# Attention on one core: seven score banks in groups of one and three, outputs and row sums in the eighth, values paused at a chunk's start, copies on VectorE

## The edit

- Scores of a tile go to one bank ("lead", always the same one) and three banks (two sets in turn). ScalarE's two exponentials of a tile have 512 and 1536 columns instead of 1024 and 1024.
- The ring P holds 8 tiles instead of 6.
- O and the row sums share the eighth bank ("both"). Values of a chunk begin in its iteration 3; iterations 0, 1 and 2 hold the row-sum groups of the chunk before. From iteration 3 on a tile's values are issued in whole or in column halves, two halves per iteration and three in iterations 9, 10, 17, 18, 25 and 26.
- VectorE copies O and L. The row sums of a chunk wait for O's copy, the next chunk's values for L's copy.
- VectorE has one accumulator and 23 adds a chunk (24 before); DMAs add 7 tiles (6 before); the last tile is multiplied by ones straight from P.

```diff
-RING = 6
-NBUF = 3
+RING = 8
 LAG = 2
-SUM_D = [4, 9, 14, 19, 23, 27]
-SUM_V = [j for j in range(JT) if j not in SUM_D]
+SUM_D = [3, 7, 11, 16, 20, 24, 29]
+SUM_PE = JT - 1
+SUM_V = [j for j in range(SUM_PE) if j not in SUM_D]
+ADDS = len(SUM_V) - 1
+PV_FROM = 3
+PV_MORE = [9, 10, 17, 18, 25, 26]
...
+def halves_by(i):
+
+    return sum(3 if k in PV_MORE else 2 for k in range(PV_FROM, i + 1))
...
+                        lead, both = psO, psL
...
                                 def scores(c, j):
 
                                     cs = slice(c * CH, (c + 1) * CH)
+                                    rest = bank[(c * JT + j) % 2]
+                                    dst = [lead] + [rest[:, k * CH:(k + 1) * CH] for k in range(G - 1)]
                                     for n, (kp, qp) in enumerate(TERMS):
                                         for h in range(G):
                                             rows = slice(h * D, (h + 1) * D)
-                                            dst = buf[(2 * (c * JT + j) + h // 2) % NBUF]
-                                            last = nc.tensor.matmul(dst[:, (h % 2) * CH:(h % 2 + 1) * CH],
-                                                                    K[rows, kp, j * 128:(j + 1) * 128],
+                                            last = nc.tensor.matmul(dst[h], K[rows, kp, j * 128:(j + 1) * 128],
                                                                     Q[rows, qp, cs], start=(n == 0), stop=(n == 2))
...
+                                def values(c, j, lo, hi):
+                                    if j == 0 and lo == 0 and c:
+                                        pe.wait_ge(s_l_free, c)
...
+                                def sums_of_acc(c):
+                                    pe.wait_ge(s_o_free, c + 1)
+                                    pe.wait_ge(s_add, (c + 1) * ADDS)
...
+                                    if i == 0 and c:
+                                        sums_of_acc(c - 1)
+                                    if i == 1 and c:
+                                        sums_of_tile(c - 1)
+                                    if i == 2 and c:
+                                        sums_of_dma(c - 1)
+                                    if c < NC:
+                                        at, end = halves_by(i - 1), halves_by(i)
+                                        while at < end:
+                                            j, odd = divmod(at, 2)
+                                            if odd or at + 1 == end:
+                                                values(c, j, odd * CH // 2, (odd + 1) * CH // 2)
+                                                at += 1
+                                            else:
+                                                values(c, j, 0, CH)
+                                                at += 2
...
+                                for n in range(NC * JT):
+                                    r = n % RING * G
+                                    act.wait_ge(s_ready, n + 1)
+                                    if n >= RING:
+                                        slot_free(n - RING)
+                                    nc.scalar.activation(P[:, r, :], lead, ACT.Exp, scale=SCORE).then_inc(s_exp, 1)
+                                    nc.scalar.activation(P[:, r + 1:r + G, :],
+                                                         bank[n % 2].rearrange("p (u n) -> p u n", n=CH),
+                                                         ACT.Exp, scale=SCORE).then_inc(s_exp, 1)
...
+                                for c in range(NC):
+                                    if c:
+                                        output_out(c - 1)
                                     for n in range(ADDS):
...
+                                        nc.vector.tensor_tensor(acc[:], old, P[:, r:r + G, :], ALU.add).then_inc(s_add, 1)
+                                        if n == 0 and c:
+                                            sums_out(c - 1)
```

More of the change, by code:

```diff
@@ L37 @@
 SCORE = 1.0 / (QS * QS * float(D) ** 0.5)
-RING = 6
-NBUF = 3
+RING = 8
 LAG = 2
-SUM_D = [4, 9, 14, 19, 23, 27]
-SUM_V = [j for j in range(JT) if j not in SUM_D]
-def adds_through(j):
[L49 to L63, removed]
+SUM_D = [3, 7, 11, 16, 20, 24, 29]
[4 more added lines that the diff above has]
+PV_MORE = [9, 10, 17, 18, 25, 26]
+def adds_through(j):
+    return max(1, sum(1 for t in SUM_V if t <= j) - 1)
+def halves_by(i):
+    return sum(3 if k in PV_MORE else 2 for k in range(PV_FROM, i + 1))
 TERMS = [(0, 0), (0, 1), (1, 0)]
-assert SUM_V[:4] == [0, 1, 2, 3] and ADDS % 2 == 0
+assert SUM_V[:2] == [0, 1] and halves_by(JT - 1) == 2 * JT and JT % RING == 0
 def conv_seq(nc, x, wqkv, wproj, gw, tw, pw, ww, vectors, biases, out, r_dram, r1_dram):
@@ L87, in conv_seq @@
         bank = [scores6[:, i * 3 * CH:(i + 1) * 3 * CH] for i in range(2)]
-        buf = [scores6[:, i * 2 * CH:(i + 1) * 2 * CH] for i in range(NBUF)]
         psOL = root.enter_context(nc.psum_tensor("psOL", [128, 2 * CH], F32))
@@ L351, in layer0 @@
                         P = sb(c2, "P", [128, RING * G, CH])
-                        acc = sb(c2, "acc", [128, 3, G, CH])
+                        acc = sb(c2, "acc", [128, G, CH])
+                        accD = sb(c2, "accD", [128, G, CH])
+                        s_dma = sem(c2, "s_dma")
                         s_ready = sem(c2, "s_ready")
@@ L356, in layer0 @@
                         s_add = sem(c2, "s_add")
-                        s_dma = sem(c2, "s_dma")
                         s_sum = sem(c2, "s_sum")
@@ L385, in values @@
                                     r = (c * JT + j) % RING * G
                                     for h in range(G):
-                                        last = nc.tensor.matmul(psO[h * D:(h + 1) * D, :],
-                                                                V[:, j, h * D:(h + 1) * D], P[:, r + h, :],
+                                        last = nc.tensor.matmul(both[h * D:(h + 1) * D, lo:hi],
+                                                                V[:, j, h * D:(h + 1) * D], P[:, r + h, lo:hi],
@@ L389, in values @@
                                                                 start=(j == 0), stop=(j == JT - 1))
[L390 to L399, removed]
-                                    for h in range(G):
-                                        last = nc.tensor.matmul(psL[h * D:(h + 1) * D, :], ones[:], acc[:, k, h, :],
-                                                                start=(i == 0), stop=(i == len(FLUSH) - 1))
+                                    if hi == CH:
+                                        last.then_inc(s_pv, 1)
@@ new lines, in sums_of_acc @@
+                                def sums_of_acc(c):
+                                    pe.wait_ge(s_o_free, c + 1)
+                                    pe.wait_ge(s_add, (c + 1) * ADDS)
+                                    for h in range(G):
+                                        last = nc.tensor.matmul(both[h * D:(h + 1) * D, :], ones[:], acc[:, h, :],
+                                                                start=True, stop=False)
+                                    last.then_inc(s_sum, 1)
@@ new lines, in sums_of_tile, with sums_of_dma @@
+                                def sums_of_tile(c):
+                                    r = (c * JT + SUM_PE) % RING * G
+                                    for h in range(G):
+                                        last = nc.tensor.matmul(both[h * D:(h + 1) * D, :], ones[:], P[:, r + h, :],
+                                                                start=False, stop=False)
+                                    last.then_inc(s_sum, 1)
+                                def sums_of_dma(c):
+                                    pe.wait_ge(s_dma, 16 * len(SUM_D) * (c + 1))
+                                    for h in range(G):
+                                        last = nc.tensor.matmul(both[h * D:(h + 1) * D, :], ones[:], accD[:, h, :],
+                                                                start=False, stop=True)
@@ L408, in _ @@
                                     scores(0, n)
-                                for n in range(NC * JT + max(ACC_AFTER) - JT + 1):
+                                for n in range(NC * JT + PV_FROM):
                                     c, i = divmod(n, JT)
@@ L414, in _ @@
                                         scores(*divmod(n + LAG, JT))
[L415 to L418, removed]
+                                    elif n < NC * JT:
+                                        pe.wait_ge(s_exp, 2 * n + 2)
+                                    if i == 0 and c:
[14 more added lines that the diff above has]
+                                                at += 2
                             @block.scalar
                             def _(act):
[L422 to L430, removed]
```

(48 more changed lines are left out.)

## What the kernel has to compute

```python
# x: (2, 256, 64, 64); 8 heads of 32 channels, n = 4096 positions
qkv = jnp.einsum('oc,bchw->bohw', w_qkv, x)
q, k, v = ...                       # each (b, 8, 32, 4096)
scores = jnp.einsum('bhdi,bhdj->bhij', q, k) / jnp.sqrt(32)
attn = jax.nn.softmax(scores, axis=-1)
out = jnp.einsum('bhij,bhdj->bhdi', attn, v)
x = jnp.einsum('oc,bchw->bohw', w_proj, out.reshape(b, c, h, w)) + x
# then layer 1: pooled non-local attention, batch norm and residual, not touched by the change
```

## The kernel as it stood

| | |
|---|---|
| median of 3 runs | 2872.38 us (2869.79 to 2873.29) |
| the profiled execution | 2868.65 us, span 2867.0 us, granted clock 0.988 |
| TensorE matmul busy | 2579.9 us, 90% |
| ScalarE busy | 2347.1 us, 82%; of it the exponentials (L454) 1986.1 us, 2048 of 1023 ns |
| VectorE busy | 2148.8 us, 75%; of it the adds (L479) 1568.3 + 146.7 us |
| values, scores, row-sum matmuls on TensorE | 1091.2, 847.5 and 99.4 us |
| DMA of P into the third accumulator | 192 of 1 MB, 7.0 us from issue to landing |

### One profiled run, no edit

The page is one execution under the profiler, slowest core; times in us unless marked ns, Lnnn a source line. Parts: engine busy times, 40 slices in busy tenths (PEclk is TensorE's granted clock), DMA queues, the critical chain, the costliest instruction groups (busy, mean ns, idle before and its releaser), DMA issues. The chain is left out here.

```text
span 2867.0 us, 56005 instructions
## 1 busy us (share of the span) xinstructions
PE 2579.9 (90%) x23898; PEld 720.4 (25%) x23898; DVE 2148.8 (75%) x1382; ACT 2347.1 (82%) x2554; POOL 188.6 (7%) x332
## 2 busy tenths in 40 slices
PE   7999999988999999688979999999899999996889
PEld 4111111141111111233441111111411111112334
DVE  3888888857888888577538888888478888885865
ACT  4999999959999999328449999999499999993374
POOL 0000000000000000001000000000000000000110
PEclk9999999999999999999989999999999999999999
DMA  2444444414444444301114444444044444443011
GB/s 79 89 104 98 96 104 97 101 28 89 89 104 95 99 104 95 98 14 45 40 64 104 89 104 99 95 104 103 18 89 103 91 104 95 99 103 94 10 45 44
DMA packets 52404, 238.33 MB, mean 83 GB/s; under 512 B 13408, under 2 KB 14496, under 8 KB 27168
## 3 DMA queue, kind: packets, MB, share of 16 engines
q0 software_dynamic: 27648, 201.34, 32.1%
q1 hardware_dynamic: 24480, 33.16, 3.4%
HBM read 22.88 MB, written 8.68 MB: 11 GB/s over the span
## 5 line engine op out<-in xcount | busy, mean ns | idle before, releaser
L454 ACT ACTIVATE P<-scores 128x1024 f32<-128x1024 f32 x2048 | 1986.1, 1023 | 52.3 <-PE scores L375 34.7
L479 DVE TENSOR_TENSOR acc<-acc,P 128x2048 f32<-128x2048 f32 x704 | 1568.3, 2285 | 190.1 <-ACT P L454 190.1
L387 PE MATMUL psOL<-P,V 128*32 128x512 f32 x8192 | 1091.2, 605 | 0.8 <-ACT P L454 0.8
L375 PE MATMUL scores<-Q,K 32*128 32x512 f16 x12288 | 847.5, 378 | 160.7 <-ACT P L454 32.4
L375 PEld LDWEIGHTS scores<-Q,K 32*128 32x128 f16 x12288 | 227.2, 92 | 1193.6 <-ACT P L454 1070.0
L479 DVE TENSOR_TENSOR acc<-P 128x2048 f32<-128x2048 f32 x64 | 146.7, 2293 | 200.2 <-ACT P L454 191.2
L387 PEld LDWEIGHTS psOL<-P,V 128*32 128x32 f32 x8192 | 161.6, 108 | 438.2 <-issue 420.7
L504 POOL DMA_DIRECT2D acc<-P x160 | 137.7, 861 | 1324.9 <-ACT P L454 1197.7
L259 PE MATMUL scores<-X,wq_sb 128*128 128x512 f32 x256 | 128.8, 634 | 42.1 <-DMA X<-in_x 29.6
L1029 DVE SCALAR_TENSOR_TENSOR Pl<-O,Ph 128x1536 f16<-128x1536 f32 (+1 forms) x48 | 75.9, 1581 | 65.2 <-ACT Ph L1002 62.9
L995 ACT ACTIVATE O<-scores 128x1536 f32<-128x1536 f32 (+1 forms) x48 | 62.4, 1301 | 71.0 <-PE scores L930 71.0
(11 more groups left out here) (106 smaller groups left out, 1328.2 us busy)
## 6 DMA issues: line engine op xcount, KB each, us to landing
acc<-P POOLq DMA_DIRECT2D x192, 1024.0 KB, 7.0
X<-in_x SPq DMA_DIRECT2D x16, 512.0 KB, 7.3
R<-att_inv SPq DMA_DIRECT2D x32, 256.0 KB
out<-res SPq DMA_DIRECT2D x32, 256.0 KB, 2.1
R<-pool_inv SPq DMA_DIRECT2D x2, 2048.0 KB, 7.0
TB<-TA SPq DMA_DIRECT2D x2, 512.0 KB, 4.6
wq_sb<-in_w_qkv SPq DMA_DIRECT2D x1, 768.0 KB, 4.3
Ls<-L SPq DMA_DIRECT2D x32, 8.0 KB
```

The lines of the kernel that those rows point to most:

```text
L375: last = nc.tensor.matmul(dst[:, (h % 2) * CH:(h % 2 + 1) * CH], K[rows, kp, j * 128:(j + 1) * 128], Q[rows, qp, cs], start=(n == 0), stop ...
L387: last = nc.tensor.matmul(psO[h * D:(h + 1) * D, :], V[:, j, h * D:(h + 1) * D], P[:, r + h, :], start=(j == 0), stop=(j == JT - 1))
L454: nc.scalar.activation(P[:, r:r + 2, :], s3, ACT.Exp, scale=SCORE).then_inc(s_exp, 1)
L479: nc.vector.tensor_tensor(acc[:, sum_of(n)], old, new, ALU.add).then_inc(s_add, 1)
```

## Forecast, written ahead of the run

The prediction took ScalarE's exponentials, 1.956 us a tile, to bound layer 0's attention. From 2872.4 us it took 67 for boundaries and added 8 for three-half iterations and 3 for pass ends: 2816 us, range 2800 to 2846.

## On the chip

Change in run time: -5.4%.

The changed kernel took 2715.12 us (2713.42 to 2723.91, 4 runs) beside 2871.09 us for the kernel before on the same chip: a ratio of 0.9464, 95% interval 0.9441 to 0.9486. That is 156 us less. The forecast was 2816 us, within 2800 to 2846: the direction held, the size was 2.8 times too small (55 us forecast). The profiled execution of the changed kernel is its slowest, 2723.91 us; times are compared by the medians, paces by the traces.

A forecast was written before the change was run, and what follows sets the result against it.

The forecast's parts named there:

- ScalarE sets the pace, so its 1.956 us a tile stay.: In layer 0's attention, ScalarE's two exponentials, 2,048 columns a tile, set the pace; their 1.956 us a tile would stay.
- slack for TensorE's uneven iterations: In mid-chunk, scores get the three-bank exponential's 1.4 us to finish in instead of 1.0, taking in two long iterations nearly whole.
- 2.4 us lost at each boundary come back.: At chunk boundaries, two ScalarE copies and waits for TensorE lose 2.4 us; over 28 boundaries 67 us come off.
- Three-half iterations cost 0.25 us a chunk.: TensorE iterations with three halves of values take about 2.15 us; 0.25 us a chunk, 8 us in all, comes back.
- VectorE's new work lies off the path.: VectorE's chunk becomes 23 adds of 2.285 us and two copies of about 0.7, some 54 us of 62.6.
- The sum for a chunk.: For each chunk: tile pace unchanged, 2.4 us off at the boundary, 0.25 us back for three-half iterations.
- The ends of a pass.: At a pass's end the row sums now wait for O's copy; about 3 us comes back.

## Looking back

### Why the prediction was wrong

- **"ScalarE sets the pace, so its 1.956 us a tile stay."** This is the step that failed, and it is the main cause of the outcome. The pace before was set by a loop between TensorE and ScalarE: scores could be written only when the exponential of 1,024 columns had freed their banks (1.02 us), took 0.83 us, and only then could the next exponential start; with the hand-overs 1.95 us. ScalarE's own pace for the same 2,048 columns is 1.83 us: the kernel before, with one of three score terms left out, ran at 1.835 us a tile. The change puts one bank, a 0.60 us exponential, in the loop: 0.60 + 0.83 + 0.1 = 1.5 us, which no longer limits. With the bank pairs put back and all else of the change kept, the kernel took 2852.6 us against 2715.1: 137 of the 156 us. I had counted the longer exponential of three banks only as slack for TensorE's uneven iterations, not as pace.
- **What would have shown it.** The exponentials before started 0.93 and 1.03 us apart in turn: two in a row that wait for nothing need 0.92 to 0.93 us each, so ScalarE was not full. Their records were all about 1.02 us, where those of a ScalarE with a full queue are stretched (1.11 us for 1,024 columns, 0.90 against 0.60 for 512). That each late exponential started 0.04 us after scores had ended names the partner of the loop, but proves nothing alone, since with two score terms, at ScalarE's own pace, it did the same (0.05 us). The Trainium skill, page "ScalarE: Activation LUTs", section "What ACT_TABLE_LOAD costs", gives 186 ns + 0.833 ns a column for such an instruction with immediate scale and bias and an overlap of about 93 ns between neighbours. By that two exponentials of 1,024 columns take, as an estimate, 2 x (186 + 853 - 93) = 1.89 us; the run measured 1.83 us, which decides, and both are below 1.956.
- **"2.4 us lost at each boundary come back."** The mechanism was right. The loss was 65.26 - 62.6 = 2.7 us (the forecast had averaged in one shorter interval, the one that ends at a pass's end), and in the changed kernel no such loss is left: the row-sum groups start 1.8 us apart while ScalarE keeps its pace. With the two copies alone put back on ScalarE, the kernel took 39 us more.
- **"Three-half iterations cost 0.25 us a chunk."** These are the iterations in which TensorE issues three column halves of values and not two. Mis-sized. Two in a row made tiles of 2.18 + 2.18 us once and 2.03 + 2.18 us twice a chunk, against 1.81: about 1.9 us. The forecast 2.15 us for the iteration on TensorE was good (2.18 measured), but beside a tile of 1.81 us it is 0.37 over and not 0.2.
- **"VectorE's new work lies off the path."** Right, though the margin was small. Its adds took 2.29 us as before, and TensorE's row sums and first values started 0.80 us after the scores ahead of them instead of the usual 0.76 (values at 255.89, L's copy ended at 255.14 + 0.69), with ScalarE undisturbed.
- **The sum for a chunk.** 32 x (1.956 - 1.81) = 4.7 us from the shorter loop, plus 2.7 from the boundary, less 1.9 of new stalls, is 5.5 us; measured 5.40. My sum had 0 + 2.4 - 0.25.
- **The ends of a pass.** The forecast had 3 us in all for its end, and nothing for its start. From the last exponential's end to the start of L's copy the four passes took 17.0 us together before and 22.8 after, where the third row-sum group also waited for the last accumulating DMA (1.33 us in the first pass). At the start of each pass TensorE's granted clock fell: in the second pass to the lower level, 1.2 GHz, for 13.7 us from 610.9 us on, after 14.6 us at full clock (596.0 to 610.6, TensorE 12.0 us busy). That pass's first chunk took 63.0 us; with the copies back on ScalarE, which touches nothing in a first chunk, the second pass's first chunk ran at full clock and took 59.8. Over the four passes this is 9 us of the changed kernel's profiled execution. In the kernel before it came in one pass of four and cost 2.2 us there. Why it comes more often is not shown. The views (window, us, busy us of each engine, granted clock, DMA share, GB/s), first of the changed kernel, then of the one with both copies back on ScalarE:

```profile
610.70:624.20 13.50, 10.69 (x84) 2.00 (x84) 8.30 (x4) 11.23 (x12) 0.55 (x1) 0.51 0.20 78
...
621.41:681.22 59.81, 55.02 (x652) 13.04 (x656) 52.05 (x23) 59.07 (x65) 5.72 (x7) 1.00 0.52 113
```

### What to carry to other kernels

Before an engine that looks 100% busy is called the limit, look at single starts. Equal work that starts at uneven distances (0.93 and 1.03 us here) is waiting, and a start right at another engine's end names a candidate for a loop, whose pace is the sum of its links. In such a loop an uneven split of the buffers, with the small part where the next step waits, shortens the loop without making any engine faster. A loop that is shortened can bring out the next limit closely behind: here ScalarE's own pace, TensorE's uneven iterations and, once these were spread, a chain of accumulating DMAs.

### What the runs showed of the hardware

- A ScalarE instruction's record includes time behind the instruction ahead: the same exponential over 512 columns showed 0.60 us on a free engine and 0.90 us on a full one, over 1,024 columns 1.02 and 1.11 us. In mid-pass the stretch came where ScalarE was at its limit, and it was absent where the loop with TensorE set the pace.
- While these records grow, ScalarE starts tiles 1.81 us apart and not 1.83: each 512-column record is then about 0.03 us longer than the one before, so their ends are 1.83 us apart all along, and the starts too once the records have reached 0.90 us.
- Cutting the float32 values matmul into column halves cost nothing that could be seen: three halves in an iteration instead of two took TensorE 2.18 us instead of the 1.755 us of its densest normal iterations (scores at 270.46, 272.21 and 273.97 us in the changed kernel), 0.43 for a half, beside 0.88 us from a whole tile's values to the next group in the kernel before (269.19 to 270.07 us).
- TensorE's clock went into the loop. At its lower level, in the changed kernel's second pass, groups of scores started 2.17 us apart (612.55 and 614.72), each after TensorE had waited 0.70 us for the exponential of one bank; at full clock a tile took 1.81 us.
